# Making the normalised tiles of two layer norms on ScalarE in place of VectorE, in a fused tokenise, attention and mixture-of-experts kernel

### What is the reference?

```python
h = concat([tokenise(x) * gamma, txt], axis=1)      # (4, 768, 256)
h = h + attention(layernorm(h))                     # causal, gated, 16 heads
h = h + experts(layernorm(h))                       # 8 experts, top 192 tokens each

def layernorm(x, eps=1e-5):
    m = mean(x, axis=-1); v = var(x, axis=-1)
    return (x - m) / sqrt(v + eps)
```

### What does the change do?

VectorE no longer writes the tiles of `xn`, but for those of the last sample's second norm. After the root it makes one more small vector, `rt[:, 2] = -mean * root`, and ScalarE makes each tile as `root * h + rt[:, 2]`. ScalarE does tiles 0 to 2 behind the first exponentials of the second head and tiles 3 to 5 behind the second exponentials; the second norm's tiles so move from the end of the first head to the second head. TensorE's `turn_x2(r2, 0)` and VectorE's copy of it move later within the second head. At the start ScalarE makes all six tiles in a row.

```diff
-        LN_STEPS = 7 + 2 * ROOT_STEPS
-        LN2_STEPS = 3 + ROOT_STEPS
+        LN_STEPS = 8 + 2 * ROOT_STEPS
+        LN2_STEPS = 4 + ROOT_STEPS
...
                     pe.wait_ge(spread_m[1], 16 * (n + 1))
                     score_piece(n, 1, 0)
                     score_piece(n, 1, 1)
-                    if r2 is not None:
-                        turn_x2(r2, 0)
                     if r3 is not None:
                         logits(r3, 2)
                     value_pieces(n, "e")
                     weigh_values(n, 0, (0, 1, 2))
                     if more:
                         max_piece(n + 1, 0, 2)
+                    if r2 is not None:
+                        turn_x2(r2, 0)
                     if n > 0:
                         pe.wait_ge(mt_copied, 2 * n + 2)
...
+                def normed(b, tiles, done):
+                    for t in tiles:
+                        r = act.activation(xn[:, t, :], h_of[b % 2][:, t, :], ACT.Identity, bias=rt[:, 2, t:t + 1],
+                                           scale=rt[:, 1, t:t + 1])
+                    if tiles[-1] == NT - 1:
+                        r.then_inc(done, 1)
+
+                def normed_x(b, tiles):
+                    if tiles[0] == 0:
+                        act.wait_ge(ln, LN_STEPS * (b + 1))
+                        if b >= 2:
+                            act.wait_ge(x2_stored, 16 * (b - 1))
+                    normed(b, tiles, x_ready)
+
+                def normed_x2(b, tiles):
+                    if tiles[0] == 0:
+                        act.wait_ge(ln2, LN2_STEPS * (b + 1))
+                        if b > 0:
+                            act.wait_ge(x2_stored, 16 * b)
+
+                        act.wait_ge(pj_full, PJ["x", b + 1, 3] + 1)
+                    normed(b, tiles, x2_ready)
+
...
                     values_hi(n, "d")
                 def second_head(n):
-                    ahead = n + 2 < NP
+                    ahead, l5, r2 = n + 2 < NP, coming(n, 5), routed(n, 2)
+
+                    def normed_tiles(*tiles):
+                        if l5 is not None:
+                            normed_x(l5, tiles)
+                        if r2 is not None:
+                            normed_x2(r2, tiles)
+
                     exponentials(n, 1, 0)
+                    normed_tiles(0, 1, 2)
                     if n in (NP - 3, NP - 2):
                         act.wait_ge(pair_w, 4 * NP)
                         for half in range(2):
                             load_weights(act, 1, n - NP + 3, half)
                     exponentials(n, 1, 1)
+                    normed_tiles(3, 4, 5)
                     if n >= NP - 2:
                         cut_high(1, n - NP + 2, 2)
                     values_hi(n, "e")
...
                 act.wait_ge(const_in, CONSTS_IN)
                 for t in range(NTI):
                     copy_tokens(0, t)
+                normed_x(0, range(NT))
                 for i in range(4):
                     x_hi(0, i)
                 for i in range(4):
...
-                def normed_x(b, t):
-                    if t == 0:
-                        dve.wait_ge(ln, LN_STEPS * (b + 1))
-                        if b >= 2:
-                            dve.wait_ge(x2_stored, 16 * (b - 1))
-                    s = dve.tensor_scalar(xn[:, t, :], h_of[b % 2][:, t, :], mv[:, t, 0:1], rt[:, 1, t:t + 1],
-                                          ALU.subtract, ALU.mult)
-                    if t == NT - 1:
-                        s.then_inc(x_ready, 1)
+                def offsets(s, base):
+
+                    dve.wait_ge(s, base)
+                    dve.scalar_tensor_tensor(out=rt[:, 2, :], in0=mv[:, :, 0], scalar=-1.0, in1=rt[:, 1, :],
+                                             op0=ALU.mult, op1=ALU.mult).then_inc(s, 1)
+
+                def x_offsets(b):
+                    offsets(ln, LN_STEPS * b + 7 + 2 * ROOT_STEPS)
+
...
-                def normed_x2(b):
+                def last_normed_x2(b):
                     dve.wait_ge(ln2, LN2_STEPS * (b + 1))
-                    if b > 0:
-                        dve.wait_ge(x2_stored, 16 * b)
-                    if b + 1 < B:
-
-                        dve.wait_ge(pj_full, PJ["x", b + 1, 3] + 1)
+                    dve.wait_ge(x2_stored, 16 * b)
                     for t in range(NT):
                         s = dve.tensor_scalar(xn[:, t, :], h_of[b % 2][:, t, :], mv[:, t, 0:1], rt[:, 1, t:t + 1],
                                               ALU.subtract, ALU.mult)
...
                     roots(10)
+                    if l5 is not None:
+                        x_offsets(l5)
                     values_lo(n, "c")
                     if g is not None:
                         add_out(g, 2)
                     if r2 is not None:
-                        normed_x2(r2)
+                        x2_offsets(r2)
                     if t4 is not None:
                         token_variance(t4)
                     if r3 is not None:
...
                     roots(1)
                     if r1 is not None:
                         x2_moments(r1, (0, 1, 2))
-                    if r2 is not None:
-                        copy_x2(r2, 0)
                     if r3 is not None:
                         copy_logits(r3, 2)
                     values_lo(n, "e")
-                    x_tile(0)
                     roots(2)
                     if more:
                         max_piece(n + 1, 0, 2)
-                    x_tile(1)
                     roots(3)
+                    if r2 is not None:
+                        copy_x2(r2, 0)
                     if more:
                         max_piece(n + 1, 0, 3)
                     roots(4)
                     if n > 0:
                         outputs_lo(n - 1, 0)
                     roots(5)
-                    x_tile(2)
                     if r3 is not None:
                         dve.wait_ge(pj_free, PJ["logit", r3, 2] + 1)
                         top_logits(r3, probs[:])
...
                     if n > 0:
                         outputs_lo(n - 1, 1)
                     roots(9)
-                    x_tile(3)
                     if ahead:
                         project_lo(n + 2, 1)
                     top_steps(n, 1, 1)
                     roots(10)
-                    x_tile(4)
-                    x_tile(5)
                     if t4 is not None:
                         normed_tokens(t4)
                     if r1 is not None:
...
                     x_root(0, k)
-                for t in range(NT):
-                    normed_x(0, t)
+                x_offsets(0)
                 for i in range(4):
                     x_lo(0, i)
                 for i in range(4):
```

More of the change, by code:

```diff
@@ L1638, in x_root, with x2_offsets @@
                     root_step(k, ln, LN_STEPS * b + 7 + ROOT_STEPS, NT)
-                def normed_x(b, t):
-                    if t == 0:
-                        dve.wait_ge(ln, LN_STEPS * (b + 1))
-                        if b >= 2:
-                            dve.wait_ge(x2_stored, 16 * (b - 1))
-                    s = dve.tensor_scalar(xn[:, t, :], h_of[b % 2][:, t, :], mv[:, t, 0:1], rt[:, 1, t:t + 1],
-                                          ALU.subtract, ALU.mult)
-                    if t == NT - 1:
-                        s.then_inc(x_ready, 1)
+                def offsets(s, base):
[4 more added lines that the diff above has]
+                    offsets(ln, LN_STEPS * b + 7 + 2 * ROOT_STEPS)
+                def x2_offsets(b):
+                    offsets(ln2, LN2_STEPS * b + 3 + ROOT_STEPS)
                 def x_lo(b, i):
@@ L1896, in second_head @@
                     r1, r2, r3, r4 = routed(n, 1), routed(n, 2), routed(n, 3), routed(n, 4)
-                    t4, l5 = coming(n, 4), coming(n, 5)
+                    t4 = coming(n, 4)
                     more, ahead = n + 1 < NP, n + 2 < NP
@@ L1902, in roots @@
                             token_root(t4, k)
-                    def x_tile(t):
-                        if l5 is not None:
-                            normed_x(l5, t)
                     if n > 0:
@@ L2080, in _ @@
                 first_cut(3)
-                normed_x2(b)
+                x2_offsets(b)
+                last_normed_x2(b)
                 turned_rows(2, 0)
```

### What does the profiler show before the change?

How to read it: one execution, slowest core, us unless ns; L and a number is a source line. 1 busy time by engine, 2 the same in 40 slices (tenths; PEclk the granted TensorE clock), 3 DMA queues, 4 the chain that set the end, 5 groups by cost and what they waited for, 6 DMA issues and landing times.

```text
span 1161.5 us, 27118 instructions
## 1 busy us (share of the span) xinstructions
PE 1040.3 (90%) x10244; PEld 891.7 (77%) x10244; DVE 825.8 (71%) x2369; ACT 704.5 (61%) x1616; POOL 653.9 (56%) x666
## 2 busy tenths in 40 slices
PE   1468998999999899999999998999889999799996
PEld 0346886788778678878777786877689999799996
DVE  2547668777866977786797899888765799366551
ACT  0236765667656576665656665566775777386762
POOL 4027664567655557655556664556825787554433
PEclk9988999999999999999999999999999999899998
DMA  7133331113341113333213112223325656565552
GB/s 177 52 71 60 71 84 42 43 42 83 78 113 44 43 46 75 65 86 87 53 40 78 43 42 70 70 64 99 89 92 164 190 137 163 162 161 147 160 136 28
DMA packets 85416, 103.07 MB, mean 89 GB/s; under 512 B 19782, under 2 KB 78550, under 8 KB 85286
## 3 DMA queue, kind: packets, MB, share of 16 engines
q1 hardware_dynamic: 66960, 78.72, 25.2%
q0 software_dynamic: 10576, 17.13, 7.6%
q10 hardware_dynamic: 7750, 5.49, 2.2%
HBM read 50.67 MB, written 12.73 MB: 55 GB/s over the span
## 4 chain that ended last, share of the span: by engine, by line
PE 65%; DVE 18%; DMA 5%; ACT 4%; issue 4%; POOL 2%; SPq 1%; POOLq 0%; DVEq 0%; ACTq 0%
PE pj_b L750 29%; PE mx_b L750 5%; PE st_b L750 5%; PE mx_b L778 5%; PE st_b L796 4%; PE st_b L798 4%; DVE mx_b L1518 3%; PE o_b L822 3%; PE o_b L826 3%; PE o_b L824 3%; DMA img<-in_x 2%; DVE mx L1521 2%; PE tr_b L837 2%; PE pj_b L865 1%; PE st_b L801 1%
## 5 line engine op out<-in xcount | busy, mean ns | idle before, releaser
L667 POOL TENSOR_TENSOR p_lo<-p,p_hi 128x512 f16<-128x512 f32 (+1 forms) x384 | 396.3, 1044 | 313.9 <-ACT p_hi L1229 311.6
L1228 ACT ACTIVATE p<-st_b 128x512 f32<-128x512 f32 (+1 forms) x384 | 207.6, 541 | 142.0 <-PE o_b L826 72.2
L1229 ACT ACTIVATE p_hi<-st_b 128x512 f16<-128x512 f32 (+1 forms) x384 | 208.4, 543 | 0.0
L1518 DVE CUSTOM_DVE_ANT_0 mx_b<-mx_b,mask_q 128x128 f32<-128x128 f32 (+3 forms) x384 | 164.0, 466 | 19.7 <-PE mx_b L778 19.3
L798 PE MATMUL st_b<-query_max,key_max 65*128 65x512 f16 (+3 forms) x512 | 155.7, 310 | 0.0
L796 PE MATMUL st_b<-query_both,key_both 128*128 128x512 f16 (+3 forms) x512 | 149.1, 310 | 5.0 <-DMA query_max<-m_row 3.5
L822 PE MATMUL o_b<-v_hi,p_hi 128*128 128x65 f16 x1344 | 141.5, 196 | 8.4 <-DVE heads_out L1543 4.8
L778 PE MATMUL mx_b<-key_both,query_both 128*128 128x512 f16 (+3 forms) x512 | 127.3, 315 | 22.3 <-DVE mx L1518 12.7
L822 PEld LDWEIGHTS o_b<-v_hi,p_hi 128*128 128x128 f16 x1344 | 124.4, 99 | 28.8 <-DVE heads_out L1543 12.3
L824 PE MATMUL o_b<-v_lo,p_hi 128*128 128x64 f16 x1344 | 140.7, 194 | 0.0
L826 PE MATMUL o_b<-v_hi,p_lo 128*128 128x65 f16 x1344 | 140.6, 195 | 0.0
(11 more groups left out here) (187 smaller groups left out, 2946.4 us busy)
## 6 DMA issues: line engine op xcount, KB each, us to landing
w_raw<-in_L_ffn_w SPq DMA_DIRECT2D x60, 512.0 KB, 4.8
query_both<-cut_q_hi SPq DMA_DIRECT2D x128, 96.0 KB, 2.2
query_max<-cut_q_lo SPq DMA_DIRECT2D x64, 96.0 KB, 2.2
key_both<-cut_k_hi SPq DMA_DIRECT2D x64, 96.0 KB, 2.2
key_both<-cut_k_lo SPq DMA_DIRECT2D x64, 96.0 KB, 2.2
key_max<-cut_k_hi SPq DMA_DIRECT2D x64, 96.0 KB, 2.2
ffn_rows<-xn SPq DMA_DIRECT2D x4, 768.0 KB, 4.5
w_raw<-in_L_ffn_w ACTq DMA_DIRECT2D x4, 512.0 KB, 4.0
```

Source lines behind the costliest of these rows:

```text
L667: pool.tensor_tensor(p_lo[:, hd, at:at + w], p32[:, e % RING32, 0:w], p_hi[:, hd, at:at + w], ALU.subtract).then_inc(p_lo_done, 1)
L1228: act.activation(p32[:, e % RING32, 0:w], st_b[:, i % 2, 0:w], ACT.Exp, scale=SCALE)
L1229: act.activation(p_hi[:, hd, at:at + w], st_b[:, i % 2, 0:w], ACT.Exp, scale=SCALE).then_inc(st_free, 1)
L1518: r = dve.tensor_tensor_reduce(scores, scores, mask_q[:, 512 - w:512], 1.0, MASKED, ALU.add, ALU.max, mx[:, hd, col:col + 1])
```

### How fast was the old version?

| | |
|---|---|
| median of three runs | 1165.09 us |
| profiled execution, its own time | 1163.34 us |
| profiled execution, span | 1161.5 us |
| PE busy (TensorE) | 1040.3 us, 90% |
| DVE busy (VectorE) | 825.8 us, 71% |
| ACT busy (ScalarE) | 704.5 us, 61% |
| POOL busy (GpSimd) | 653.9 us, 56% |
| chain that ended last | PE 65%, DVE 18%, DMA 5%, ACT 4%, issue 4%, POOL 2% |
| L1645, first-norm tiles at the start, DVE, six from 41.80 | 2.02 us |
| L1645, all 24 first-norm tiles, DVE | 399 to 1333 ns each |
| L1686, all 24 second-norm tiles, DVE | 400 to 1352 ns each |

### Did it help?

Slower: a run takes 1.5% more time than it did.

| | before | after |
|---|---|---|
| median | 1163.53 us (4 runs) | 1181.7 us (4 runs, 1179.4 to 1188.05) |
| ratio, 95% interval | | 1.015 [1.0121, 1.0179] |
| profiled execution, its own time / span | 1163.34 / 1161.5 us | 1181.4 / 1179.2 us |
| mean granted TensorE clock | 0.978 | 0.965 |

What follows compares the result with a forecast made beforehand. The prediction took TensorE (90% busy) to bound the kernel, with VectorE full too in the changed stages. Second norm +4.8 us and first norm +3.0, about +8, were halved to +4, giving 1169 us, within 1160 to 1177.

Steps and rivals of the forecast that it cites:

- the time of the tiles: Second norm, second head: tiles wait for the first exponentials and end on ScalarE at 321.24 + 1.4 + 0.97 + 1.4 = 325.0 us.
- The price per tile: ScalarE: nearest row, 256 columns with a scale per partition, takes 473 ns; three tiles about 1.4 us, six 2.8 us.
- the net cost of that wait: Second norm's stages: stall of 2.2 us at the moved transposes, 1.6 us net, three times: +4.8 us.
- the first term, 2.2 us: Second norm: TensorE stalls 2.2 us at the moved transposes, from 322.82 until the tiles end at 325.0.
- TensorE's arrival: Second norm: TensorE reaches the moved transposes about where it began the head-output transposes, 322.82 us.
- The 0.6 us credited for VectorE's earlier normalisation: Second norm: of VectorE's 3.00 us of tiles, only about 0.6 us comes back, as an earlier normalisation.
- The first norm's stages (5, 13 and 21): ScalarE's copy of transposed outputs comes six tiles later, next transposes at 213.5 instead of 212.48: +1.0 us, three times, +3.0.
- The start: ScalarE's six tiles alone take 2.8 us at most, against 2.02 us on VectorE: under 1 us lost.
- Halving the sum: All six stages: of about +8 us only half, +4, stays, as a stall lets VectorE run ahead and later waits shrink.
- The slow case of the forecast: Late exponentials hold score buffers and GpSimd's low parts; six stages lose 2.5 us each, 1180 us; slower by over 1%: chance 0.13.

### Why was the prediction wrong?

The main cause of the 18 us is the place of the second norm's tiles, not their number. ScalarE made them behind the first and the second exponentials of the head, while TensorE, whose order is fixed, stood at their transposes 3 to 4 us earlier: 11.0 us of waiting in three stages (10, 18 and 26), each followed by a stretch at the lower clock (0.65, 0.64 and 0.64 on average over 4.8 us). The second heads of these stages, from one copy of the row maxima to the next, became 4.8, 4.8 and 2.0 us longer, 11.6 of the 17.7 us between the two profiles. With the second norm alone back on VectorE the kernel took 1167.7 us in place of 1181.7. With the same six tiles left on ScalarE but ahead of the first exponentials it took 1167.36 us, and with the tiles left where the change put them but TensorE's transposes made later 1171.81 us, against 1165.2 before.

The forecast was 1169 us, no change, within 1160 to 1177. Point by point:

- That TensorE would wait for the second norm's tiles was right, and so was the time of the tiles. They were put at 325.0 us on the clock of before, and came at 325.2 (328.07, less the 2.82 us by which after already ran late). The price per tile, taken from a copy of 473 ns, was a little low: a tile takes 596 to 598 ns, and three in a row 1.47 us, 0.49 each. By the Trainium skill, "ScalarE: Activation LUTs", section "What ACT_TABLE_LOAD costs", an activation takes 186 ns, 93 ns for each operand that is a pointer per partition and 0.833 ns per element, and overlaps its neighbour by 93 ns; with scale and bias and 256 elements that is an estimate of 585 ns, 492 ns in a row, and the trace agrees.
- The step that failed is the net cost of that wait, set at 1.6 us a stage and measured at 4.8, 4.8 and 2.0 us. Stage 10's 4.82 us is three terms. TensorE began the transposes 2.6 us behind the point where before it had begun the next block of work (325.39 against 322.82). The four transposes, 0.63 us, before done ahead of that point, now stood behind the wait. And 1.6 us were lost to the clock: 0.46 us in the transposes, 1.16 us in the work behind them. The forecast had only the first term, 2.2 us. It also placed TensorE's arrival wrongly, at 322.82 us: TensorE stood at the transposes at 321.5 on the clock of before (324.29 less 2.82), as the transposes and a wait of 0.57 us for VectorE ahead of that point were gone, so that it waited 3.9 us.
- The 0.6 us credited for VectorE's earlier normalisation could not come back here: what makes TensorE arrive earlier at a wait that another engine ends only makes the wait longer. With the tiles made ahead of the first exponentials, where almost nothing was left of that wait, the heads of stages 10 and 18 were 0.5 us shorter than before.
- The forecast had no term for the clock. The stretch behind stage 10's wait has a granted clock of 0.65, partly 1.2 GHz. Filling the wait with 22 transposes that nobody reads kept it at 1.00 there and made each of the three heads 1.7 us shorter. In the first heads of stages 11 and 19 the clock then fell, for 1.6 us each, so that the profiled spans differ by only 1.8 us; the medians went from 1181.7 to 1177.84 us. The Trainium skill, "TensorE: Matmul & The Clock Gate", section "What's actually happening", says that the throttled clock is the state of rest and activity releases it; the filled run agrees.
- The first norm's stages (5, 13 and 21) were right: 1.0 us each forecast, 1.00, 1.01 and 1.01 measured, by the mechanism named. ScalarE's copy of the transposed head outputs comes behind six tiles, and the one bank for transposed outputs is freed later. The steps on the way were 0.2 us off: on the clock of before the copy began at 212.7 us (forecast 212.5) and the next transposes at 213.7 (forecast 213.5), and 0.2 us of that came back behind them. With the first norm back on VectorE these stages were within 0.01 us of before.
- The start was forecast at under 1 us lost, and did not enter the sum. TensorE's wait there grew from 12.4 to 13.7 us, 1.3 us, and was 12.4 again with the first norm back on VectorE. The rest of the 2.8 us up to stage 4 differs between executions: before's profile had a clock of 0.95 over its first 70 us, all others 0.78 to 0.80, and the wait for the images was 25.7 to 27.0 us.
- Halving the sum, since "a stall lets VectorE run ahead", was wrong. The forecast took VectorE to be full in these stages, but in before it was busy for 93% of stage 10's second head and 83% of stage 5's. From stage 11 to stage 13 the lag of after behind before stayed at 7.6 to 7.7 us. TensorE is busy for 92% of those stages and more, and the lost time did not come back. Where VectorE was the full engine (98% busy from 690 to 720 us in before) its relief did reach TensorE: in the second head of stage 26 TensorE's wait for the normalised head outputs fell from 1.7 to 0.5 us. But that is only 1.2 of the 2.8 us by which stage 26 lost less than stage 10. The other 1.6 us are the clock: in this head it fell in before too, so its price was not new there. With the tiles made ahead of the first exponentials the head kept 1.00 and was 2.9 us shorter than before, by about 1.6 us of clock and 1.3 us of relief. The fall in before, in stretches (us, busy of PE, PEld, DVE, ACT and POOL, then the granted clock, the DMA share and GB/s):

```profile
716.00:718.00 2.00, 0.65 (x18) 0.65 (x19) 1.93 (x9) 0.66 (x2) 2.00 (x2) 0.94 0.00 0
718.00:720.00 2.00, 2.00 (x12) 1.18 (x10) 1.91 (x6) 0.49 (x1) 0.02 (x1) 0.50 0.00 0
720.00:722.00 2.00, 2.00 (x10) 1.55 (x9) 0.91 (x2) 1.09 (x2) 0.13 (x1) 0.71 0.00 0
```

- The slow case of the forecast, 1180 us by late exponentials, came near the measured time by another path. With the tiles ahead of the exponentials the exponentials began 1.2 us later, and the kernel took only 1167.36 us.

Open: of the 17.7 us between the two profiles, 1.8 us arose behind attention, where the code is nearly the same, and -1.5 us in untouched stages. These were not tried apart. Behind the last copy of the row maxima the profiles of the seven kernels took from 331.3 to 335.5 us, so 1.8 us lie within what executions differ by.

### What carries over to other kernels?

When work moves to an engine with more idle time, its total load says little: ask at what moment the consumer in fixed order reaches it, and put the work into the idle time that ends before that moment (here 1.66 us of it stood just ahead of the exponentials). For the engine that bounds the kernel, count a new wait as the delay of the next block of work, plus the work that had been done ahead of it, plus the stretch at the lower clock behind it. Ask too whether the clock already fell there before. Credit an earlier arrival only when nothing else ends the wait.

### What did the hardware show that was not expected?

- Added work made heads faster: 22 transposes that nobody reads, put into a wait of 3.9 us, kept the clock at 1.00, and the three heads were 5.0 us shorter together. In the profiled executions 1.8 us of that reached the end, as the clock fell in two later heads instead.
- The clock can fall in one execution and not in another at the same work. Stage 14 of before has TensorE idle for 1.3 us at the longest, and a clock of 0.70 and 0.50 in the next stretches; with the second norm alone put back on VectorE, the same stage with the same wait has 1.00. From one head's copy of its row maxima to the next this makes steps of 1.5 to 1.6 us, more than what a first-norm stage lost:

Before, stretches in stage 14 (us, busy of PE, PEld, DVE, ACT and POOL, then the granted clock, the DMA share and GB/s):

```profile
418.00:420.00 2.00, 0.72 (x9) 0.38 (x5) 1.97 (x7) 1.14 (x3) 1.56 (x2) 1.00 0.43 105
420.00:422.00 2.00, 1.39 (x7) 1.25 (x5) 0.63 (x2) 1.53 (x5) 0.67 (x1) 0.70 0.00 1
422.00:424.00 2.00, 2.00 (x29) 1.77 (x29) 0.49 (x1) 0.51 (x2) 0.88 (x2) 0.50 0.00 0
```

The same stage with the second norm alone put back:

```profile
424.00:426.00 2.00, 0.63 (x6) 0.28 (x4) 1.97 (x7) 1.11 (x4) 1.30 (x2) 1.00 0.60 144
426.00:428.00 2.00, 1.48 (x22) 1.40 (x23) 0.37 (x1) 1.59 (x7) 0.94 (x1) 1.00 0.01 5
428.00:430.00 2.00, 2.00 (x43) 1.57 (x40) 1.33 (x5) 0.26 (x2) 0.60 (x2) 1.00 0.00 0
```
